# Two attention layers in one kernel on eight cores: late transfers in three portions, a new order of all steps, and an idle matmul more at each own-maxima and score step of stage A

## The edit

Three things. The transfers behind the first operands are sent in three portions instead of in one: last-layer weights and four rows (256 KB) after the second own-maxima step in the new order; the selection matrices and B's extra rows after the first score step; six rows (384 KB) with the feed-forward weights. The rows are reordered in memory for this, their semaphore becomes two, and the sum of `bet[1]` and `b2b` moves into `fold_feed`. The order of all steps, their banks and their idle matmuls are written anew: 67 idle matmuls instead of 56, of which each of the four own-maxima (XA) and four score steps (SA) of stage A has one more. M of stage A waits for the identity matrix, as it now comes ahead of CTB.

```diff
@@ -61,19 +61,19 @@
 
 
 ORDER = """
-KA@6+7 QA@2 VA@3 XA0.1@01 XA0.0@45 VZC CTB@6 XA1.1@23 KB@1 MA0@6 XA1.0@45 SA0.0@23 LWC SA0.1@56 WFB MA1@2 PA0.0 HB@0
-CN PA0.1 PA0.2 PA0.3 BO@1 RA0 DA0@6+2 SA1.0@23 WA0@4 SA1.1@01 OA0@5 PA1.0 NA0 PA1.1 CTC@4 PA1.2 PA1.3 RA1 XTB0@2 DA1@4
-QB0@3 WA1@1 OA1@5+4 NA1 QSB0.0@3 KC@2 xB0.1@56+1 XB0.0@01+1 XTB1@4 QB1@2+3 QSB0.1@6 XB0.2@45 VB@0 QSB1.1@2+1 XB0.3@30
-mB0.0@1 QSB1.0@6 xB0.5@34 SB0.1@01+2 xB0.4@56 mB0.1@2 XB0.7@34 SB0.0@01+1 XB0.6@56+1 SB0.3@23 mB0.2@4 xB1.0@01+2
-SB0.2@23 xB1.1@56 PB0.0 SB0.5@01 SB0.4@23 MB0.3@4 PB0.1 XB1.3@56 SB0.7@01 XB1.2@23 SB0.6@45 PB0.2 xB1.4@01 mB1.0@6 WFF
-PB0.3 xB1.5@23 RB0 SB1.1@45 MB1.1@0 HF@1 DB0@6 SB1.0@23 XB1.7@01 WB0@4 SB1.2@56 SB1.3@23 MB1.2@4 OB0@0 SB1.5@56
-SB1.4@01 NB0 xB1.6@23+1 PB1.0 TB0@6 UB0@4+2 MB1.3@6 SB1.6@23+3 FB0@6 GB0 SB1.7@01 PB1.1 PB1.2 PB1.3 YB0 RB1 XTC0@0
-DB1@2 QC0@5 WB1@2 OB1@6+1 QSC0.0@1 QSC0.1@3 NB1 xC0.0@01 TB1@4 xC0.1@23+1 UB1@6+1 XC0.2@01 XC0.3@52 mC0.0@4+2 FB1@6
-GB1 SC0.0@45+2 SC0.1@01+1 YB1 VC@6 xC0.5@45+2 xC0.4@23+2 XTC1@1 QC1@0+3 mC0.1@5 PC0.0 xC0.7@23 xC0.6@01 SC0.2@45
-QSC1.0@6+1 SC0.3@23 MC0.2@5 QSC1.1@4 xC1.1@01 SC0.5@56 xC1.0@23+1 mC0.3@4 SC0.4@01 XC1.2@56 PC0.1 XC1.5@01 mC1.0@2+1
-SC0.7@56 xC1.3@34 PC0.2 XC1.4@12 SC0.6@56 SC1.0@34+1 SC1.1@01 MC1.1@2 XC1.6@56 PC0.3 SC1.2@23 xC1.7@01 SC1.3@56
-MC1.2@4+1 PC1.0 RC0 SC1.4@01 SC1.5@23 MC1.3@5+1 DC0@4+1 SC1.7@56 SC1.6@01 PC1.1 PC1.2 WC0@3 PC1.3 OC0@0 RC1 DC1@5+1
-NC0 WC1@3+1 OC1@0+1 NC1
+KA@5+8 VZC QA@4 VA@6+1 XA0.1@12+1 XA0.0@34+1 XA1.1@56+1 MA0@4 XA1.0@01+1 SA0.0@56+1 CTB@3 CN MA1@1 HB@5+1 KB@4
+SA0.1@56+1 SA1.0@01+1 PA0.0 PA0.1 PA0.2 PA0.3 RA0 BO@2 DA0@1 WA0@3+1 OA0@4+1 SA1.1@23+1 PA1.0 PA1.1 WFB CTC@0+1 NA0
+PA1.2 PA1.3 RA1 LWC XTB0@2 DA1@1 QB0@6 WA1@5+2 OA1@4 NA1 QSB0.0@5 KC@4 XB0.0@35 XTB1@6+2 xB0.1@01+1 QB1@3+1 QSB0.1@6
+VB@4 xB0.2@01 QSB1.1@3 xB0.3@45 QSB1.0@6 xB0.5@23 mB0.0@0+1 xB0.4@56+1 SB0.1@01 mB0.1@2+1 XB0.7@34 SB0.0@01 xB0.6@56+1
+SB0.3@23 mB0.2@4 xB1.0@01 PB0.0 xB1.1@56 SB0.2@23 MB0.3@4+1 SB0.5@01 SB0.4@23 xB1.3@56 PB0.1 SB0.7@01 xB1.2@23
+SB0.6@56 mB1.0@4 PB0.2 xB1.4@01 xB1.5@23 PB0.3 RB0 SB1.1@45 MB1.1@0 HF@1 DB0@6 SB1.0@23 XB1.7@10 WB0@4+1 SB1.2@56
+MB1.2@2 WFF SB1.3@34 OB0@1 SB1.5@56 NB0 SB1.4@01+1 XB1.6@32 PB1.0 TB0@6 UB0@3+1 MB1.3@6+1 SB1.6@01+2 FB0@6 GB0
+SB1.7@45 PB1.1 PB1.2 PB1.3 RB1 YB0 XTC0@0+1 DB1@3 QC0@4+1 WB1@0 OB1@2+1 NB1 QSC0.0@0 xC0.0@23+2 TB1@6+2 xC0.1@45
+xC0.2@01+1 UB1@2 QSC0.1@6 xC0.3@45 MC0.0@0 FB1@2 SC0.0@34+1 VC@0+1 SC0.1@12+3 GB1 YB1 xC0.5@56 XTC1@0+3 xC0.4@23
+QC1@4+2 mC0.1@6 PC0.0 xC0.7@23 SC0.2@45 xC0.6@01 QSC1.0@6 SC0.3@23 MC0.2@5 QSC1.1@4 xC1.1@01 SC0.5@56 XC1.0@23+1
+mC0.3@4+2 SC0.4@01 XC1.2@56+2 PC0.1 xC1.5@01 XC1.3@34 mC1.0@2 SC0.7@56+1 PC0.2 XC1.4@12 SC0.6@56 SC1.1@01 SC1.0@34
+MC1.1@2 XC1.6@56 PC0.3 xC1.7@01 RC0 SC1.2@23 SC1.3@56 MC1.2@4 PC1.0 SC1.4@12 SC1.5@34 MC1.3@0 DC0@6 SC1.6@01 PC1.1
+SC1.7@34 PC1.2 PC1.3 RC1 WC0@5 DC1@3+1 OC0@4 WC1@0+3 OC1@5+1 NC0 NC1
 """
@@ -158,6 +158,7 @@
 def one_batch(nc, a, out, plan):
     STEPS, ACT_AT, DVE_AT, SPLIT_AT = plan.steps, plan.act_at, plan.dve_at, plan.split_at
     RAW_AT, BEFORE = plan.raw_at, plan.before
+    own_steps = {name: [s.key for s in STEPS if (s.name, s.stage) == (name, "A")] for name in "XS"}
 
     with ExitStack() as ctx:
         def sb(name, shape, dt=F32):
@@ -219,8 +220,8 @@
         bvb, zero = sb("bvb", [P, 2, P]), sb("zero", [P, P])
         bo2 = sb("bo2", [P, 2, D])
         rows = sb("rows", [P, 10, D])
-        bob, b2b, gam, bet = rows[:, 0:2, :], rows[:, 2, :], [rows[:, 3 + i, :] for i in range(4)], \
-            [rows[:, 7 + i, :] for i in range(3)]
+        bob, b2b = rows[:, 0:2, :], rows[:, 4, :]
+        gam, bet = [rows[:, i, :] for i in (2, 5, 7, 9)], [rows[:, i, :] for i in (3, 6, 8)]
         kmu, kmask = sb("kmu", [1, LK], U8), sb("kmask", [1, LK], BF16)
         slot_mask, slot_slope, slot_k, slot_q = (cols[:, SLOTS * i:SLOTS * i + SLOTS] for i in range(4))
         cbq_col, b1_cols, k_col = cols[:, 16:17], cols[:, 17:21], cols[:, 21:22]
@@ -240,7 +241,8 @@
         first_loaded, second_loaded = sem("first_loaded"), sem("second_loaded")
         marks_loaded, sel_loaded = sem("marks_loaded"), sem("sel_loaded")
         ctx_loaded, cross_loaded, last_loaded = sem("ctx_loaded"), sem("cross_loaded"), sem("last_loaded")
-        feed_loaded, rows_loaded, mask_loaded = sem("feed_loaded"), sem("rows_loaded"), sem("mask_loaded")
+        feed_loaded, rows_first, rows_rest, mask_loaded = (sem("feed_loaded"), sem("rows_first"), sem("rows_rest"),
+                                                           sem("mask_loaded"))
         k_extra = {s: sem(f"k_extra_{s}") for s in "BC"}
         k_stored = {s: sem(f"k_stored_{s}") for s in "BC"}
         k_stacked = {s: sem(f"k_stacked_{s}") for s in "BC"}
@@ -323,15 +325,22 @@
                                      [:, LOCAL * g + first:LOCAL * g + first + LOCAL // 2, :]
                                      ).then_inc(k_stacked[s], 16)
 
-            sp.wait_ge(dve_filled, DVE_AT["X", "A", 0, 1] + 1)
+            def load_rows(first, last, loaded):
+                sp.dma_start(rows[:, first:last, :],
+                             a["vectors"][first:last, :].rearrange("(o v) d -> o v d", o=1
+                                                                   ).to_broadcast([P, last - first, D])
+                             ).then_inc(loaded, 16)
+
+            sp.wait_ge(dve_filled, DVE_AT[own_steps["X"][1]] + 1)
+            sp.dma_start(cross[:, 3 * P:], a["last"]).then_inc(last_loaded, 16)
+            load_rows(0, 4, rows_first)
+            sp.wait_ge(act_filled, ACT_AT[own_steps["S"][0]] + 1)
+            sp.dma_start(sel[:, :, :, :].rearrange("p l i n -> p (l i n)"), a["c_sel"]).then_inc(sel_loaded, 16)
             load_extra(sp, "B")
-            sp.dma_start(cross[:, 3 * P:], a["last"]).then_inc(last_loaded, 16)
-            sp.dma_start(sel[:, :, :, :].rearrange("p l i n -> p (l i n)"), a["c_sel"]).then_inc(sel_loaded, 16)
-            sp.dma_start(rows[:, :, :], a["vectors"].rearrange("(o v) d -> o v d", o=1).to_broadcast([P, 10, D])
-                         ).then_inc(rows_loaded, 16)
             stack_k("B")
             sp.wait_ge(pv_done, BEFORE["R", "A", 1, 0]["P"])
             sp.dma_start(feed[:, :], a["feed"]).then_inc(feed_loaded, 16)
+            load_rows(4, 10, rows_rest)
             load_extra(sp, "C")
             sp.wait_ge(mask_made, 1)
             sp.wait_ge(k_extra["C"], 32)
@@ -566,6 +575,7 @@
                                                   stop=(j == 3 and part == 2), skip_group_check=True)
                 elif name == "M" and s == "A":
 
+                    need(ident_loaded, 16)
                     need(dve_emptied, max(DVE_AT["X", s, t, i] for i in range(2)) + 1)
                     for j in range(SLOTS):
                         mm = nc.tensor.transpose(dst[:, j * P:(j + 1) * P], mz[t][:, j * P:(j + 1) * P], ident[:, :])
@@ -808,7 +818,7 @@
 
             def last_layer_norm(t, dst):
                 at, steps, i = NORM_AT["F"], norm_steps[t], 2
-                dve.wait_ge(rows_loaded, 16)
+                dve.wait_ge(rows_rest, 16)
                 nc.vector.scalar_tensor_tensor(z[:, t, :], y[:, t, :], bag[:, t, 0:1], gam[i], ALU.subtract, ALU.mult
                                                ).then_inc(steps, 1)
                 dve.wait_ge(steps, at + 5)
@@ -841,7 +851,7 @@
                     dve.wait_ge(dve_filled, DVE_AT[step.key] + 1)
                     src = banks_of(step.key)
                     if name == "BO":
-                        dve.wait_ge(rows_loaded, 16)
+                        dve.wait_ge(rows_first, 16)
                         nc.vector.tensor_tensor(bo2[:, :, :], src[:, 0:2 * D].rearrange("p (i d) -> p i d", d=D), bob,
                                                 ALU.add).then_inc(dve_emptied, 1)
                     elif name == "M":
@@ -911,6 +921,8 @@
             def fold_feed():
                 pool.wait_ge(feed_loaded, 16)
                 nc.gpsimd.tensor_scalar(w1_fold[:, :], w1, gain_cols[:, 1:2], None, ALU.mult).then_inc(fold1_made, 1)
+                pool.wait_ge(rows_rest, 16)
+                nc.gpsimd.tensor_tensor(res_bias[:, 1, :], bet[1], b2b, ALU.add).then_inc(res_bias_made, 1)
 
             def bias_columns():
 
@@ -990,9 +1002,8 @@
                     pool.wait_ge(x_loaded, 16)
                     for tile in range(QT):
                         residual(tile, "A", x[0], bo2[:, 0, :])
-                    pool.wait_ge(rows_loaded, 16)
+                    pool.wait_ge(rows_first, 16)
                     nc.gpsimd.tensor_tensor(res_bias[:, 0, :], bet[0], bo2[:, 1, :], ALU.add).then_inc(res_bias_made, 1)
-                    nc.gpsimd.tensor_tensor(res_bias[:, 1, :], bet[1], b2b, ALU.add).then_inc(res_bias_made, 1)
                 elif name == "K" and s != "A":
 
                     pool.wait_ge(act_emptied, ACT_AT[step.key] + 1)
@@ -1132,9 +1143,9 @@
```

(6 more changed lines are left out.)

## What the kernel has to compute

```
# layer 0
sa = mha(x, x, swq.., mask: j <= i and i - j < 64, bias: slope_h * (j - i))     # stage A
x  = layernorm(x + sa, g1, be1)
ca = mha(x, ctx, cwq.., no mask)                                                # stage B
x  = layernorm(x + ca, g2, be2)
ff = gelu(x @ w1 + b1) @ w2 + b2
x  = layernorm(x + ff, g3, be3)
# layer 1
q, c = rmsnorm(x, g_q), rmsnorm(ctx, g_c)
x  = rmsnorm(x + mha(q, c, Wq, Wk, Wv, Wo, mask of keys), g_out)                # stage C
```

## Baseline

| | us |
|---|---|
| median of 3 runs | 119.13 |
| the runs | 117.95, 119.13, 119.14 |
| the profiled execution, its own time | 119.27 |
| its span on the slowest core (core 2) | 117.5 |
| spans of all cores | 110.7 to 117.5 |

### One profiled run, no edit

The page is one execution under the profiler, slowest core; times in us unless marked ns, Lnnn a source line. Parts: engine busy times, 40 slices in busy tenths (PEclk is TensorE's granted clock), DMA queues, the critical chain, the costliest instruction groups (busy, mean ns, idle before and its releaser), DMA issues.

```text
span 117.5 us, 3974 instructions; the slowest of 8 cores (110.7 to 117.5 us)
## 1 busy us (share of the span) xinstructions
PE 103.8 (88%) x1698; PEld 68.3 (58%) x1698; DVE 73.9 (63%) x159; ACT 68.2 (58%) x112; POOL 48.1 (41%) x131
## 2 busy tenths in 40 slices
PE   6999995699988997899997999789999989999930
PEld 2777674557866374356665668454656645567610
DVE  5747647230215799996988515569868899853151
ACT  2281433104332657698869996358874985989300
POOL 7996199760040593335520603034154231630011
PEclk9999999555579999999999999999999999999997
DMA  3847998192007407480000000000000000000000
GB/s 94 160 131 117 214 362 293 25 210 51 0 0 221 54 6 273 132 142 0 6 0 0 6 0 6 0 0 0 6 0 0 0 6 0 6 3 6 0 22 22
DMA packets 5969, 7.56 MB, mean 64 GB/s; under 512 B 688, under 2 KB 5312, under 8 KB 5952
## 3 DMA queue, kind: packets, MB, share of 16 engines
q1 hardware_dynamic: 5488, 7.10, 23.7%
q10 hardware_dynamic: 432, 0.21, 0.6%
q0 software_dynamic: 32, 0.00, 0.0%
HBM read 5.59 MB, written 1.70 MB: 62 GB/s over the span
## 4 chain that ended last, share of the span: by engine, by line
PE 57%; DVE 24%; issue 8%; POOL 5%; ACT 3%; POOLq 1%; DVEq 0%
DVE negmax L743 16%; PE pv L491 11%; PE ps L375 8%; PE ps L450 5%; PE ps L469 5%; PE ps L397 4%; PE ps L425 4%; POOL rs L970 3%; PE ps L543 2%; PE ps L577 2%; PE ps L602 2%; PE ps L539 2%; PE ps L588 2%; PE ps L438 1%; PE ps L585 1%
## 5 line engine op out<-in xcount | busy, mean ns | idle before, releaser
L678 ACT ACTIVATE probs<-ps 128x1024 f32<-128x1024 f32 x36 | 35.4, 1024 | 12.8 <-PE ps L450 8.6
L743 DVE TENSOR_REDUCE negmax<-ps 128x1 f32<-128x512 f32 (+1 forms) x46 | 38.8, 893 | 2.9 <-PE ps L397 2.6
L491 PE MATMUL pv<-probs,vp 128*32 128x128 f32 (+1 forms) x640 | 20.9, 278 | 2.3 <-issue 2.3
L375 PE MATMUL ps<-idle 128*128 128x512 bf16 x56 | 19.6, 422 | 1.8 <-DVE idle L706 1.0
L970 POOL TENSOR_TENSOR rs<-ms,minushalf 128x1 f32<-128x1 f32 x10 | 5.6, 565 | 33.9 <-DVE ms L796 24.1
L491 PEld LDWEIGHTS pv<-probs,vp 128*32 128x32 f32 x640 | 16.3, 118 | 5.5 <-issue 4.4
L375 PEld LDWEIGHTS ps<-idle 128*128 128x128 bf16 x56 | 5.7, 111 | 6.8 <-issue 2.7
L675 ACT ACTIVATE qst<-ps,cols 128x512 bf16<-128x512 f32 x8 | 5.5, 688 | 3.8 <-PE ps L564 3.7
L684 ACT CAST qst<-ps 3x256 bf16<-3x256 f32 x16 | 5.7, 359 | 2.5 <-PE ps L577 2.3
L738 DVE TENSOR_REDUCE mz<-ps 128x8 f32<-128x1024 f32 x4 | 4.9, 1226 | 3.3 <-PE ps L425 3.2
L564 PE MATMUL ps<-qs,sel 128*128 128x128 bf16 x96 | 6.7, 219 | 0.2 <-DVE qs L772 0.2
(11 more groups left out here) (143 smaller groups left out, 170.1 us busy)
## 6 DMA issues: line engine op xcount, KB each, us to landing
sel<-in_c_sel_dram SPq DMA_DIRECT2D x1, 768.0 KB, 7.0
kstB<-k_parts_B SPq DMA_DIRECT2D x4, 192.0 KB, 4.5
kstC<-k_parts_C SPq DMA_DIRECT2D x4, 192.0 KB, 3.9
rows<-in_vectors_dram SPq DMA_DIRECT2D x1, 640.0 KB, 8.2
feed<-in_feed_dram SPq DMA_DIRECT2D x1, 512.0 KB, 5.4
cross<-in_last_dram SPq DMA_DIRECT2D x1, 384.0 KB, 5.1
k_parts_B<-ksB SPq DMA_DIRECT2D x1, 384.0 KB, 6.5
k_parts_C<-ksC SPq DMA_DIRECT2D x1, 384.0 KB, 3.0
```

Of the source, the lines that this page charges most:

```text
L375: nc.tensor.matmul(dst.rearrange("p (a b) -> p a b", b=P), idle[:, :], idle[:, :].rearrange("p (o b) -> p o b", o=1).to_broadcast([P, 4, P ...
L491: mm = nc.tensor.matmul(pv[32 * j:32 * j + 32, t, dst:dst + n], vp[i][:, 2 * t + c if s == "A" else c, 4 * quad + j, :], probs[t][:, src:s ...
L678: ins = nc.scalar.activation(probs[t][:, n * 1024:(n + 1) * 1024].rearrange("p (g n) -> p g n", g=2), src, ACT.Exp, scale=SCALE)
L743: return nc.vector.tensor_reduce(dst[..., n:n + 1], src, AX.X, ALU.max, negate=True)
```

## Expected

Bound by TensorE's chain in stage A, with a stop for instructions and core 2's clock loss. XTB0 at 30.0 (29.15 - 2.11 - 0.49 + 2.82 + 0.65) plus 82.6 gives span 112.6, time 114.3 us; range 112.6 to 118.4.

## On the chip

The kernel now needs 3.5% less time.

| | before | changed |
|---|---|---|
| median, us | 119.13 | 114.53 |
| lowest to highest | 117.95 to 119.23 (4 runs) | 114.47 to 114.68 (4 runs) |
| profiled execution, its span | 119.27, 117.5 | 114.57, 112.8 |

The ratio is 0.965, with a 95% interval from 0.958 to 0.972. Forecast were 114.3 us.

The account below looks back on a forecast made before the run.

Parts of the forecast that it names:

- the hole: Stage A, PA0.1: TensorE stops after the 14th of 16 matmuls, read as out of instructions; expected gone, -2.11 us.
- the wait of XTB0: End of stage A: XTB0 waited 0.49 us for NA0; expected gone, -0.49 us.
- core 2's clock loss: Core 2, behind the stop in PA0.1: mean granted clock 0.935; expected gone with that stop, worth 4.8 us there.
- Transfers in portions: Stage A: constants sent in portions let the instruction packet come in time; -2.11 us and the clock loss gone.
- rival 1: Stage A: the stop for instructions moves instead of going; 116.4 us, up to 121.2 with clock loss; chance 0.10.
- The idle matmuls: Up to XTB0: eight on own-maxima and score steps, KA's and the others net; +2.82 us, lower bound 2.17.
- Keys of stage B: XB0.0 at 34.4 us: key gathers land at 32.1 to 34.1 us; cost 0, bounds 0 and +2.
- The order in B and C: Behind XTB0: more merged maxima reductions save VectorE time; -0.3 us taken, from -0.7 to +2.7.
- Rival 4: Stages B and C: the new order holds banks too long, +1 to +2.7, 115.3 to 117 us; chance 0.07.
- rival 2: Stage B: clock falls as the new order takes idle matmuls from its head; 119.1 to 121.9 us; chance 0.09.
- Constants: Last 384 KB go with feed, w1's fold (1.57 us) directly ahead of OB0's power; cost 0, bounds 0 and 1.57.

Follow-up runs that it names:

- experiment 1: Kernel before with its own order and idle matmuls, only the transfers sent in the three portions: 117.04 us, ratio 0.987.
- experiment 4: Changed kernel with all its constants (2,048 KB) in one portion after the first own-maxima step: 114.65 us, ratio 0.969.
- experiment 10: Changed kernel without the eight own idle matmuls, third transfer held behind B's key gathers, all constants in one portion: 114.71 us, ratio 0.968.
- 7: Changed kernel without the eight own idle matmuls, third portion sent only once the gathers of B's keys have landed: 112.70 us, ratio 0.947.
- experiment 5: Changed kernel without the eight idle matmuls at stage A's own-maxima and score steps: 114.5 us, ratio 0.957.
- experiment 8: Changed kernel up to the end of stage A, with order, banks and idle matmuls of before from XTB0 on: 115.24 us, ratio 0.968.
- 3: Kernel before in its old order, with the three portions and the eight own idle matmuls: 118.94 us, ratio 1.007.
- experiment 9: Old order with the portions, but selection matrices and B's extra rows sent behind the gathers of B's keys: 117.98 us, ratio 0.998.

## Afterwards

### Why the prediction came out, and where it did not

**The number.** Span 112.8 for 112.6 us, XTB0 at 30.21 for 30.0, XB0.0 at 34.58 for 34.4, and behind XTB0 82.6 for 82.6. These are core 5's times. XTB0 near 30 us and spans within 1 us were forecast for every core; XTB0 starts between 28.7 and 30.2 us and the spans differ by 1.5, so a fit to 0.2 us is in part luck. What was due to leave left: the hole, the wait of XTB0, and core 2's clock loss. Hole and loss went together, as was said (core 2's mean clock is 1.000; with the hole it was 0.935).

**The step that failed is "Transfers in portions"**: it credited them with the 2.11 us and the clock. Alone they bring a ratio of 0.987, whose interval includes 1, as the hole comes back one packet later (experiment 1: rival 1, to which I gave 0.10 for the whole change); and with the rest of the change in place, they can be taken out at no cost (experiment 4). Only where the own idle matmuls are gone as well do they count (experiment 10 against 7). The working had the right parts. It counted entries (the 698 take in 7 semaphore instructions, and the stops of the runs stand 256 entries apart, not 261; neither changes the argument), found the packet asked for at 440 to 490, and found that it would be needed only "near 21 us". It then put the gain down to the emptier queue, and never worked out how long the 256 entries take in either order. That difference, 5.8 against 3.4 us, is enough: with the old lag of 2.8 to 4.0 us, packet and resume need 5.2 to 6.4 us, so a hole of 1.8 to 3.0 us against 3.4, and of 0.6 at most against 5.8. It also looked at one packet. The next, due at 954, has 4.1 us in the old order and 5.1 in the new.

**The idle matmuls.** +2.82 for the whole order fits the start of XTB0, though no run took it apart from the other terms. In the changed kernel as it stands, though, they are not mere cost. The stretch from 442 to 698 has two of them (5.8 instead of 5.4 us), and they keep XB0.0 behind the key gathers. Taken out alone, they bring nothing that can be told (experiment 5); with the gathers protected, taking them out brings 1.8 us (ratio 0.947 instead of 0.965). The prediction's price for the eight, 1.72 us, was right; that other steps would lean on the delay it did not see.

**Keys of stage B.** "It fits by 0.3 to 2.3 us" was right on seven cores and failed by 1.2 us on core 7. The landing behind the third portion (6.4 us there and up to 8.1 in experiment 5, against 4.5 in the earlier trace rows) was under-priced. It did not set the end.

**The order in B and C.** Taken as -0.3 us. Against the kernel before it is -0.2 us behind XTB0, and against the old order in the same place -0.7 (experiment 8); both are inside the bounds. Rival 4 did not happen, and neither did rival 2: the window of 37 to 41 us has the full clock. Row of core 2, for the earlier trace rows:

```profile
37.00:41.00 4.00, 3.66 (x45) 2.81 (x44) 3.93 (x6) 2.37 (x5) 3.33 (x7) 1.00 0.52 102
```

**Constants.** No cost seen: the fold of w1 takes 1.57 us as before, and the power behind it waits another 1.11 us for VectorE in the changed kernel:

```profile
56.84 1.57 POOL L923 TENSOR_SCALAR w_fold<-feed,cols 128x512 f32<-128x512 f32 x1
58.38 0.45 POOL L925 TENSOR_TENSOR res_bias<-rows 128x128 f32<-128x128 f32 x1
59.95 0.57 POOL L982 TENSOR_TENSOR rs<-ms,minushalf 128x1 f32<-128x1 f32 x1 [1.11 <-DVE ms L806]
```

**The backlog.** With nearly empty queues (experiments 1 and 3 at entry 442) the lag is 0.4 to 0.9 us, behind 2 MB it is 1.5 to 4.8, and in experiment 9 up to 6.8. One data packet of the trace there took 0.16 us (97.9% of 16 engines for 6.8 us, over 677 packets), so a wait for a single one explains none of this. Nor does the packet wait until the data queue has run dry: on core 5 of the kernel before it starts at 19.09 us, and data packets take 84% of the 16 engines from there to 20 us. Over the window of the earlier trace rows it is 81.7%. What else the lag depends on is not shown; on core 5 of the changed kernel it was 1.3 us though no data packet moved in the microsecond before. That the backlog matters is shown: with the order as it was, the portions bring the lag at entry 442 from 2.8 to 4.0 us down to 0.5 to 0.7, and in the changed order, going back to one portion brings it from 0.5 to 1.3 us up to 2.4 to 3.7.

### What to carry to other kernels

A gap of TensorE of over 1 us whose releaser is "issue", at the same entry on each core, was here a late instruction packet: count the entries back by one packet, and compare the time that TensorE needs for them with the packet's lag plus its way in. Bulk transfers kept out of this race (lag 0.5 to 0.7 us instead of 2.8 to 4.0 at entry 442) and long instructions of few entries put into it (5.8 us for 256 entries instead of 3.4) both won it here, and one packet in time says nothing of the next (experiment 1: in time at 698, late at 954 on all cores). Look for what a cured delay was shielding: here idle matmuls hid a transfer sent too early, and one wait in the transfer queue took their place for 1.8 us less.

### What the runs showed of the hardware

Stops of over 1 us for instructions stand only after entries 698, 954 and 1210, 256 apart. TensorE resumed 2.2 to 2.6 us after the late packet started, though the packet's own transfer took 0.9 to 1.6 us; with the queues 98% full (experiment 9) it was up to 3.1 us. In the windows shown, a hole or a wait that left TensorE 0.27 to 2.5 us busy in 4 was followed by a granted clock of 0.50 to 0.68 in the next 4 us, behind a late packet (experiments 1 and 9) as behind late keys (experiment 5). Not every such stretch was: in the kernel before, core 5 was busy for 2.61 us of the 4 from 20 us on and kept the full clock.
